# One-hots with nodes side by side, made slot by slot with comparison and weight in one VectorE operation, in a graph-network kernel

### Which function is being tuned?

```python
h = jnp.maximum(_layernorm(x, axis=-1), 0.0)
# layer 0: row, col = src, dst
B = jnp.exp(-edge_weight)
x = x + segment_sum(B[:, None] * h[dst], src, num_segments=3125)
...
# layer 2
aggr_msg = segment_sum(edge_attr_64, src, num_segments=3125)
```

### What does the change do?

The one-hots lie as [slot, node] instead of [node, slot], so that the 125 (padded 128) nodes of a slot are adjacent. For each group VectorE runs 16 operations of 125 elements in place of two of 1000: for each of the four slots one comparison for the source one-hot, and three of comparison and multiplication at once, whose key and weight are per-partition scalars in f32. ScalarE's weighting is gone. The keys are copied once more, to f32, at each cut, behind a wait, and one group's lag between VectorE and TensorE is gone.

```diff
--- before.py
+++ after.py
@@ -699,10 +699,11 @@
 
         window = sb("window0", [128, NW, 2, ROW], I32)
 
-        weight = sb("weight0", [128, 2, NW, 2], BF16)
-        hot = sb("one_hots_0", [128, NG, 2, PE_COLS, 4], BF16)
-        low_w = sb("low_weights0", [128, NW, 2])
-        weighted = sb("weighted0", [128, NG, 3, PE_COLS, 4], BF16)
+        weight = sb("weight0", [128, 3, NW, 2])
+        keys_f = sb("keys_f", [128, 2, NW, 2])
+        iota_n = sb("iota_n", [128, NP], F16)
+        by_src = sb("by_src0", [128, NG, 4, PE_COLS], BF16)
+        weighted = sb("weighted0", [128, NG, 3, 4, PE_COLS], BF16)
         mat = sb("mat0", [NP, 3, 2, NP])
         staged_t, staged_e = sb("staged_t0", [D, NP]), sb("staged_e0", [NP, 3 * D + 1])
         h_diag = sb("h_diag", [NP, D])
@@ -710,16 +711,16 @@
         ps_t = ctx.enter_context(nc.psum_tensor("ps_agg_t", [D, 512], F32))
         ps_e = ctx.enter_context(nc.psum_tensor("ps_agg_e", [PE_COLS, 512], F32))
         filled = g["filled"]
-        freed, hots, built, copied, staged, added, pchain, diag_in, keyed, made, low_done = (sem(n) for n in (
-            "freed0", "onehots0", "built0", "copied0", "staged0", "added0", "pool_chain0", "diag_in0", "keyed0", "made0",
-            "low_done0"))
+        freed, hots, built, copied, staged, added, pchain, diag_in, keyed = (sem(n) for n in (
+            "freed0", "onehots0", "built0", "copied0", "staged0", "added0", "pool_chain0", "diag_in0", "keyed0"))
 
         with nc.Block() as block:
             @block.gpsimd
             def _(pool):
 
-                nc.gpsimd.memset(hot[:, :, :, NP:PE_COLS, :], 0.0)
-                nc.gpsimd.memset(weighted[:, :, :, NP:PE_COLS, :], 0.0)
+                nc.gpsimd.memset(by_src[:, :, :, NP:PE_COLS], 0.0)
+                nc.gpsimd.memset(weighted[:, :, :, :, NP:PE_COLS], 0.0)
+                nc.gpsimd.tensor_copy(iota_n[:], g["iota4"][:, :, 0])
 
         with nc.Fori(0, rnd_count) as rnd:
             with nc.Block() as block:
@@ -729,8 +730,6 @@
 
                 @block.vector
                 def _(dve):
-                    dve.sem_inc(hots, 2)
-
                     def make(q, n):
                         k = q * NG + n
                         if n in CUTS:
@@ -739,43 +738,42 @@
                             for i in range(w0 // 2, w1 // 2):
                                 dve.wait_ge(filled[i], q * 32 + 32)
 
-                            dve.wait_ge(hots, k + 1)
-                            dve.wait_ge(low_done, q * NG + w1 // 2)
+                            dve.wait_ge(hots, k)
                             of = window[:, w0:w1].bitcast(F32)
-                            work_out_keys(nc, g, q, of[:, :, :, EA_W + M_DST], of[:, :, :, EA_W + M_KEY], w0, w1)
+                            work_out_keys(nc, g, q, of[:, :, :, EA_W + M_DST], of[:, :, :, EA_W + M_KEY], w0, w1).then_inc(keyed, 1)
                             w_parts = window[:, w0:w1].bitcast(BF16)[:, :, :, 2 * (EA_W + M_W):2 * (EA_W + M_W) + 3]
-                            nc.vector.tensor_copy(weight[:, :, w0:w1, :].rearrange("p a w j -> p w j a"), w_parts[:, :, :, 0:2])
-                            nc.vector.tensor_copy(low_w[:, w0:w1, :].unsqueeze(3), w_parts[:, :, :, 2:3]).then_inc(keyed, 1)
-                            dve.wait_ge(keyed, q * (len(CUTS) - 1) + CUTS.index(n) + 1)
+                            nc.vector.tensor_copy(weight[:, :, w0:w1, :].rearrange("p a w j -> p w j a"), w_parts)
+                            c = 2 * (q * (len(CUTS) - 1) + CUTS.index(n))
+                            dve.wait_ge(keyed, c + 1)
+                            alone(dve, g)
+                            nc.vector.tensor_copy(keys_f[:, :, w0:w1, :], g["keys"][:, bass.ds(q, 1), :, w0:w1, :]
+                                                  .rearrange("p o k w j -> p (o k) w j")).then_inc(keyed, 1)
+                            dve.wait_ge(keyed, c + 2)
 
                         dve.wait_ge(freed, k + 1)
-                        both_one_hots(nc, g, hot[:, n, :, 0:NP, :], g["keys"][:, bass.ds(q, 1), :, 2 * n:2 * n + 2, :]
-                                      .rearrange("p o k w j -> p (o k) w j")).then_inc(made, 1)
-
-                    def weigh(q, n):
-
-                        dve.wait_ge(made, q * NG + n + 1)
-                        nc.vector.tensor_tensor(
-                            weighted[:, n, 0:2, 0:NP, :], hot[:, n, OF_DST, 0:NP, :].unsqueeze(1).to_broadcast([128, 2, NP, 4]),
-                            weight[:, :, 2 * n:2 * n + 2, :].rearrange("p a w j -> p a (w j)").unsqueeze(2)
-                            .to_broadcast([128, 2, NP, 4]), ALU.mult).then_inc(hots, 1)
-
-                    lagged(dve, make, [(1, weigh)])
+                        for s in range(4):
+                            w, j = 2 * n + s // 2, s % 2
+                            nc.vector.tensor_scalar(by_src[:, n, s, 0:NP], iota_n[:], keys_f[:, OF_SRC, w, j:j + 1], None, ALU.is_equal)
+                            for a in range(3):
+                                last = nc.vector.tensor_scalar(weighted[:, n, a, s, 0:NP], iota_n[:], keys_f[:, OF_DST, w, j:j + 1],
+                                                               weight[:, a, w, j:j + 1], ALU.is_equal, ALU.mult)
+                        last.then_inc(hots, 1)
+
+                    lagged(dve, make, [(0, lambda q, n: None)])
 
                 @block.tensor
                 def _(pe):
                     def build_matrix(q, n):
                         k = q * NG + n
-                        pe.wait_ge(hots, k + 3)
-                        pe.wait_ge(low_done, k + NG + 1)
+                        pe.wait_ge(hots, k + 1)
 
                         pe.wait_ge(copied, k + 1)
                         for w in range(2):
                             for j in range(2):
                                 for a in range(3):
                                     s = 2 * w + j
-                                    last = nc.tensor.matmul(ps_mat[ring(n)][:, w, :], weighted[:, n, a, :, s],
-                                                            hot[:, n, OF_SRC, 0:NP, s], start=(j == 0 and a == 0),
+                                    last = nc.tensor.matmul(ps_mat[ring(n)][:, w, :], weighted[:, n, a, s, :],
+                                                            by_src[:, n, s, 0:NP], start=(j == 0 and a == 0),
                                                             stop=(j == 1 and a == 2))
                         last.then_inc(built, 1)
 
@@ -793,7 +791,7 @@
                             nc.tensor.matmul(ps_t[:, 0:NP], h_diag[:] if final else h[:, 2 * n + w, :], mat[:, ring(n), w, :],
                                              start=first, stop=final)
                             for j in range(2):
-                                last = nc.tensor.matmul(ps_e[:, 0:3 * D + 1], hot[:, n, OF_SRC, :, 2 * w + j],
+                                last = nc.tensor.matmul(ps_e[:, 0:3 * D + 1], by_src[:, n, 2 * w + j, :],
                                                         window[:, 2 * n + w, j, 0:EA_W].bitcast(BF16)[:, 0:3 * D + 1],
                                                         start=first and j == 0, stop=final and j == 1)
                         last.then_inc(freed, 1)
@@ -803,16 +801,6 @@
                 @block.scalar
                 def _(act):
                     act.sem_inc(copied, 2)
-                    act.sem_inc(low_done, NG)
-
-                    def weigh_low(q, n):
-
-                        act.wait_ge(made, q * NG + n + 1)
-                        for t in range(4):
-                            last = nc.scalar.activation(weighted[:, n, 2, 0:NP, t], hot[:, n, OF_DST, 0:NP, t], ACT.Copy,
-                                                        scale=low_w[:, 2 * n + t // 2, t % 2:t % 2 + 1])
-                        last.then_inc(low_done, 1)
-
                     def copy_matrix(q, n):
                         k = q * NG + n
                         act.wait_ge(built, k + 1)
@@ -828,7 +816,7 @@
                             nc.scalar.activation(staged_t[:], ps_t[:, 0:NP], ACT.Copy)
                             nc.scalar.activation(staged_e[:], ps_e[0:NP, 0:3 * D + 1], ACT.Copy).then_inc(staged, 1)
 
-                    lagged(act, weigh_low, [(1, copy_matrix), (2, stage)])
+                    lagged(act, copy_matrix, [(1, stage)])
 
                 @block.gpsimd
                 def _(pool):
@@ -849,7 +837,7 @@
                             alone(pool, g)
                         nc.gpsimd.tensor_tensor(cnt[:, bass.ds(q, 1)], cnt[:, bass.ds(q, 1)],
                                                 staged_e[:, 3 * D:3 * D + 1], ALU.add).then_inc(added, 1)
-            clear(nc, filled + [freed, hots, built, copied, staged, added, pchain, diag_in, keyed, made, low_done])
+            clear(nc, filled + [freed, hots, built, copied, staged, added, pchain, diag_in, keyed])
 
 
 def pass_by_dst(nc, g, rnd_count):
```

### Where does the old version spend its time?

One profiled execution on the slowest core, in us unless ns is written; L12 is line 12 of the kernel. 1 busy time (PEld: TensorE's weight loads), 2 busy tenths in 40 slices (PEclk: granted clock), 3 DMA queues, 4 the chain that ended last, 5 costly groups with the idle time before them and its releaser, 6 DMA issues. The chain is left out here.

```text
span 3315.9 us, 60883 instructions
## 1 busy us (share of the span) xinstructions
PE 2147.1 (65%) x18284; PEld 1702.9 (51%) x18284; DVE 1646.2 (50%) x3154; ACT 1152.6 (35%) x2987; POOL 1147.7 (35%) x1110
## 2 busy tenths in 40 slices
PE   0032332333223323229999999999699879999998
PEld 0022222222222222217777777777577668888886
DVE  6932222222222222244554544545589677777774
ACT  0000000000000000116666666666355435555554
POOL 0077888888888878840000000000122100000000
PEclk9555555555555555559999999999799879999998
DMA  1022222222222222234444444444000026676762
GB/s 54 0 74 67 80 79 67 79 71 75 79 67 79 76 72 79 69 95 126 126 126 126 124 127 128 125 125 126 0 0 0 0 59 202 194 203 198 207 192 83
DMA packets 272654, 319.95 MB, mean 96 GB/s; under 512 B 79211, under 2 KB 246123, under 8 KB 272623
## 3 DMA queue, kind: packets, MB, share of 16 engines
q1 hardware_dynamic: 206623, 250.55, 26.0%
q0 software_dynamic: 66000, 69.02, 8.1%
HBM read 249.49 MB, written 69.03 MB: 96 GB/s over the span
## 5 line engine op out<-in xcount | busy, mean ns | idle before, releaser
L555 POOL DMA_INDIRECT sorted_rows<-rowbuf,posbuf x825 | 1029.3, 1248 | 421.5 <-issue 421.5
L530 PE MATMUL ps_q<-w1a_bot_twice,ea_t 128*125 128x128 f32 x900 | 232.7, 436 | 811.9 <-ACT ea_t L300 732.6
L530 PEld LDWEIGHTS ps_q<-w1a_bot_twice,ea_t 128*125 128x125 f32 x900 | 201.8, 324 | 861.3 <-ACT ea_t L300 764.5
L777 PE MATMUL ps_mat<-one_hots,weighted 128*128 128x125 bf16 x3900 | 504.0, 294 | 62.6 <-ACT weighted L812 56.0
L812 ACT ACTIVATE weighted<-one_hots,low_weights 128x125 bf16<-128x125 bf16 x1300 | 476.4, 564 | 49.4 <-DVE one_hots L661 48.8
L431 DVE TENSOR_TENSOR rest<-ea,rowbuf 125x704 f32<-125x704 f32 x75 | 67.3, 898 | 838.6 <-ACT rowbuf L295 838.4
L777 PEld LDWEIGHTS ps_mat<-one_hots,weighted 128*128 128x128 bf16 x3900 | 435.7, 116 | 64.3 <-DVE weighted L758 63.0
L295 ACT ACTIVATE rowbuf<-ea 125x704 bf16<-125x704 f32 x75 | 59.2, 790 | 1147.6 <-DMA sorted_rows<-rowbuf,posbuf 1118.0
L1067 PE MATMUL ps_msg_t<-by_src,msg 128*64 128x125 f32 x2600 | 349.6, 276 | 0.0
L844 POOL TENSOR_TENSOR agg_t<-agg_t,staged_t 64x125 f32 x25 | 11.2, 449 | 822.5 <-ACT staged_e L829 822.5
L1083 ACT ACTIVATE turned<-ps_turn 125x512 bf16<-125x512 bf16 x325 | 194.0, 597 | 259.4 <-PE ps_turn L1044 257.7
(11 more groups left out here) (221 smaller groups left out, 2864.7 us busy)
## 6 DMA issues: line engine op xcount, KB each, us to landing
window<-sorted_rows SPq DMA_DIRECT2D x1300, 165.0 KB, 2.5
ea<-in_edge_attr_dram SPq DMA_DIRECT2D x75, 343.8 KB
sorted_rows<-rowbuf,posbuf POOLq DMA_INDIRECT x825, 3.5
x<-in_x_dram SPq DMA_DIRECT2D x1, 781.2 KB
out_dram<-x SPq DMA_DIRECT2D x3, 250.0 KB
src_i<-in_src_dram SPq DMA_DIRECT2D x1, 402.8 KB
dst_i<-in_dst_dram SPq DMA_DIRECT2D x1, 402.8 KB
ew<-in_edge_weight_dram SPq DMA_DIRECT2D x1, 402.8 KB
```

Of the source, the lines that this page charges most:

```text
L530: last = nc.tensor.matmul(ps_q[:, a, 0:w], ea_t[0:w, a, 0:EP], wa2[0:w, 0:w], start=True, stop=True)
L555: nc.gpsimd.indirect_dma_start(g["rows"], bass.IndirectOffsetOnAxis(ap=posbuf[j][:, t:t + 1], axis=0), rowbuf[j][:, t, :], None).then_inc( ...
L777: last = nc.tensor.matmul(ps_mat[ring(n)][:, w, :], weighted[:, n, a, :, s], hot[:, n, OF_SRC, 0:NP, s], start=(j == 0 and a == 0), stop=( ...
```

### What were the times without the change?

| what | value |
|---|---|
| time, median of 3 runs | 3313.84 us (3312.83 to 3314.25) |
| the profiled execution: its time, its span | 3317.74 us, 3315.9 us |
| matrix-building matmuls (L777), first to last start | 1470.5 to 2347.9 us, 3900 of them |
| 1800 to 2200 us: TensorE busy | 400.0 us, granted clock 1.00 |
| 1800 to 2200 us: weight loads busy | 295.8 us |
| 1800 to 2200 us: VectorE busy | 200.4 us |
| 1800 to 2200 us: ScalarE busy | 264.3 us |
| 1800 to 2200 us: share of DMA | 0.45 |
| one-hots (L661), weighting (L758) on VectorE | 676 and 675 ns each for 1000 elements, starts 0.59 us apart |
| weighting on ScalarE (L812), copy of the matrix (L821) | 564 and 388 ns each |

### What was expected?

VectorE was to bound the changed pass: 325 x 3.1 + 25 x 3 = 1083 us against 878, about 200 us more, shaded to 180. Forecast 3495 us, range 3370 to 3590.

### Did it help?

Run time went up by 9.7%.

The changed kernel takes 3636.32 us (median of 4 runs, 3622.7 to 3641.67) against 3313.34 us (3309.78 to 3314.25): a ratio of 1.0971, 95% interval 1.094 to 1.1002. It is slower by 323 us. The profiled execution took 3622.7 us, with a span of 3620.8 us; it is the fastest of the four.

What follows compares the result with a forecast made beforehand.

Steps and rivals of the forecast that it cites:

- TensorE's gain: Twelve matrix-building matmuls of a group: 123 to about 60 ns each, TensorE down 0.75 us to about 1.95 us a group.
- VectorE becomes the pace: Pass of layers 0 and 2: VectorE, at 3.0 to 3.2 us a group, sets the pace and TensorE's gain is lost.
- the size of the term for VectorE's group: Sixteen VectorE operations of 125 elements: four at 0.15 and twelve at 0.20 to 0.22 us, 3.0 to 3.2 us a group.
- may overlap: Scalar reads of successive VectorE operations may partly overlap, so about 200 us more was shaded to 180.
- The cuts: Key work at the three cuts of each tile, with the new copy, adds about 3 us a tile.
- That scalar reads overlap and an operation costs 0.12 us: Rival: reads overlap entirely in independent VectorE operations; 2.15 us a group, about 3135 us; chance of faster 0.12.

### Why was the prediction right in direction and too small in size?

The prediction was slower, 3495 us with a range of 3370 to 3590. It came out slower, but 141 us beyond the point and 46 us outside the range.

- **TensorE's gain: right.** It was forecast that with the nodes adjacent the twelve matmuls of a group fall from 123 to about 60 ns each, because the moving operand no longer has a stride of four elements. They take 63 ns wherever TensorE has its full clock, and with the layout changed alone 0.75 us for twelve. The forecast was read from transposes of the kernel before, with strided weights and adjacent moving data, at 62 ns. These rows point to the moving operand's stride, but the two strides were not tried apart on this matmul. The forecast of 1.95 us a group for TensorE held too: with VectorE's scalars taken out, TensorE set the pace with 1.92 us.
- **VectorE becomes the pace: right, and it is the main cause of the measured outcome.** Sixteen operations of 125 elements hold VectorE 3.33 us a group, where two of 1000 held it 1.18 us and TensorE needed 2.70 us. In the changed kernel VectorE is busy 390.5 of 400 us, and TensorE's matmuls and weight loads waited 418 and 496 us for it in a pass of 1182 us. What fills those 3.33 us is mostly not the elements but a price for each operation and each scalar (a key or weight that VectorE reads once per partition): with the weight replaced by a constant the kernel took 3394 us, with neither key nor weight read as a per-partition scalar 3088 us, and with only 32 of 125 nodes, but both scalars, still 3521 us. An operation costs 0.102 us with no such scalar, 0.163 us with one, 0.223 us with two; its 125 elements are about 0.03 us of that, by the kernel with 32 nodes. So the group's 3.33 us are about 1.1 us for starting sixteen operations, 0.5 us for elements and 28 x 0.06 = 1.7 us for scalars. The scalars alone are more than the 0.65 us by which the group grew (2.69 to 3.33 us between cuts); without them the change would have been a gain. Part of the work also moved: four of the sixteen operations make the third weight part, which ScalarE made before, and cost 4 x 0.223 = 0.89 us of VectorE's group. Leaving it on ScalarE was not tried; ScalarE would need four plain one-hots by target, 4 x 0.163 us, so that an estimate from these prices is 3.1 us a group, still above 2.7.
- **The step that failed: the size of the term for VectorE's group, 3.1 us forecast and 3.33 us measured.** The prediction had rows of a two-scalar operation at 0.19 us and a one-scalar one at 0.13 us for 2 elements, and added 0.03 us for 125. That gives 0.22 and 0.16, which is what was measured (0.223 and 0.163), and 3.28 us a group. But it then wrote 0.20 to 0.22 and 0.15, took the middle, 3.1 us a group, and took off another 20 us because the scalar reads "may overlap". They don't: in a run of independent operations each scalar cost its 0.06 us. 0.23 us over 325 groups is 75 us; with the 20 us, that is 95 of the 141.
- **The cuts: too small.** About 3 us a tile was set. Measured between the source one-hots on their two sides, less one slot, the three cuts of a tile cost 1.0, 1.3 and 1.5 us, 3.8 in all, and the slots between them, most of all those beside GpSimd's additions, another 0.3 us. One us a tile is 25 us. The last 20 us or so are not the pass: the medians lie 18 us further apart than the two profiled executions (323 against 305 us), and the rest is rounding.
- **Rivals.** That scalar reads overlap and an operation costs 0.12 us was the way to a gain, given 12%: the measured 0.163 and 0.223 us exclude it. TensorE's granted clock did fall, from 1.00 to 0.82, but at 98% busy VectorE sets the time, and its trace shows no wait for TensorE: the lower clock cost nothing that can be seen. The removed lag of one group costs nothing for the same reason. Neither was tried by itself.

The Trainium skill, page "VectorE: DVE Perf Modes", section "The TRN2 errata — SBUF-src ops pay a fixed extra latency per instruction", gives 58 cycles and the elements divided by the mode's factor for an operation, at 0.96 GHz, and advises tiles of at least 512 elements. Worked out for 125 elements in the mode of four, that is an estimate of 93 ns; the trace has 102 ns with no per-partition scalar, so it agrees within a tenth there. The further 60 ns for each per-partition scalar are known from the runs with and without them.

### What carries over to other kernels?

Before a wide VectorE operation is cut into narrow ones with per-partition scalars, price each narrow one with its fixed cost and its scalars (here 0.10 us with 125 elements, and 0.06 us for each scalar) and multiply by the count: fusing comparison and multiplication saved a pass over the data but cost eight times the operations. When rows of small operations already give a price, take it whole: a discount for an overlap that no row shows went the wrong way here. A layout that makes one engine's step twice as fast is worth testing apart from the way its data are made: with the layout changed alone the kernel took 3254.8 us against 3327.3 us, a gain of 2%.

### What did the hardware show that was not expected?

- In the kernel with the layout changed alone, VectorE's two operations of 1000 bf16 elements slowed from 0.675 to 1.19 us when only the order of the dimensions changed; 0.52 us more for 1000 elements. The cause was not tried by itself.
- GpSimd suffers beside such operations: its additions of 125x64 took 0.32 us before and after the change, and 1.12 us in the kernel with the layout alone, where VectorE's long operations with two tensor inputs were running nearly all the time. Before the change none of the 75 additions fell on one of VectorE's long operations, so the 0.32 us there are those of an addition alone. In the changed kernel 57 of 75 ran beside the narrow operations and still took 0.32 us. Group rows of GpSimd in the pass, with the layout alone (line, operation, count, busy us and mean ns, idle before and its releaser):

```profile
L851 POOL TENSOR_TENSOR agg_e<-agg_e,staged_e 125x64 f32 x72 | 80.9, 1124 | 8.8 <-POOL agg_e L851 8.8
```

  and in the changed kernel:

```profile
L834 POOL TENSOR_TENSOR agg_e<-agg_e,staged_e 125x64 f32 x72 | 23.2, 323 | 8.8 <-POOL agg_e L834 8.8
```

  The reverse shows too: in the changed kernel a slot beside GpSimd's additions took 0.95 us (1807.62 to 1808.57 us) instead of 0.83, and with the layout alone VectorE's operations beside them started 1.23 us apart instead of 1.11. The Trainium skill, page "SBUF — State Buffer", section "SBUF: two separate sides", says that VectorE and GpSimd share a pair of ports, which a VectorE operation with two inputs in SBUF or a GpSimd instruction that reads SBUF holds to its end while the other is blocked. An addition that takes 0.8 us longer beside operations 1.11 us apart agrees with that. That VectorE lost time beside the additions is in line with it too, but its 0.12 us are less than the 0.32 us of an addition and do not show which instruction held the ports.
- TensorE's granted clock fell in the changed kernel, whose TensorE waits: 0.82 on average from 1800 to 2200 us, against 1.00 before. At the end of a tile, behind a wait of 2.27 us, the twelve matmuls took 1.31 us up to the next start, twice the 0.76 us, near to what the lower of the two levels (1.2 against 2.4 GHz) would make of them; a group later they took 0.84. The 115 groups with slow matmuls are all among groups 0 to 4 and 7 to 9 of a tile, so they follow the cuts before groups 0, 2 and 7; yet behind a wait of 2.86 us at 1810.46 us the twelve took 0.76 us again, so a long wait alone does not foretell it. At the lower level (0.50 from 1832.0 to 1835.3 us) TensorE's group takes 3.3 us, as long as VectorE's: had the clock been any lower or VectorE any faster there, TensorE would have been the slower of the two. Timeline of TensorE, after:

```profile
1802.10 1.38 PE L775 MATMUL ps_mat<-by_src,weighted 128*128 128x125 bf16 x12 [2.27 <-DVE weighted L758]
1803.41 0.68 PE L791 MATMUL ps_agg_t<-mat,h 125*64 125x125 f32 x2
...
1805.43 0.90 PE L775 MATMUL ps_mat<-by_src,weighted 128*128 128x125 bf16 x12
1806.27 0.43 PE L791 MATMUL ps_agg_t<-mat,h 125*64 125x125 f32 x2
```

- The clock can also explain most of the spread between executions. TensorE waits 3.1 us before the closing stage (the last 38 us before the change, which does not touch it), and a few us into it the granted clock is 0.50 in all four profiled executions compared here. In the kernels before and after the change it came back to 1.00 (3295 to 3305 us before, 3600 to 3610 us after). In the profiled executions with the layout alone and with 32 nodes it stayed at 0.50 to the end, and the stage took 51.7 and 52.9 us instead of 37.9. With the layout alone that execution took 3266.9 us, the other three 3253.0 to 3255.2. The 18 us by which the medians above differ more than the profiles are of this size, but no slower execution of the changed kernel was traced. The same eight matmuls, before and with the layout alone:

```profile
3297.52 1.08 PE L1156 MATMUL f_out<-W2b,hidden 64*125 64x64 f32 x8
```

```profile
3243.30 1.94 PE L1161 MATMUL f_out<-W2b,hidden 64*125 64x64 f32 x8
```
